# A graph network layer with a sort of its edges: iotas, weight layout and the lanes of late sort steps moved between engines, and the order of the first gathers changed

## What was changed

GpSimd writes the iotas as floats and the two bf16 halves of the edge numbers (partition, and column plus 1) directly, fills in another order, and prepares only the three-way bf16 split of one bias, loaded with one output channel per partition; TensorE transposes it and ScalarE scales it into place. ScalarE lays out the other weights, ahead of the square root of the layer norm. VectorE makes the unit vectors, after the eighth step. In the 26 late steps ScalarE makes all five lanes as sign(iota - lane + 0.5), a step function, summed in a PSUM bank of its own; at the end ScalarE copies the sum, and TensorE multiplies it with a matrix of differences, which turns steps into one-hot lanes, onto the bank of the first 8 steps. GpSimd gathers the records of the second group before the node rows of the first.

```diff
-KS_ACT = 3
+KS_ACT = 5
...
         @block.gpsimd
...
+            g_.iota(iota_f[:], pattern=[[1, 256]], base=0, channel_multiplier=0,
+                    allow_small_or_imprecise_dtypes=True).then_inc(s_pool_const, 1)
...
+            g_.memset(bin_reset, 1.0).then_inc(s_reset, 1)
...
+            g_.iota(halves_of_edge[:, :, 0], pattern=[[0, EC]], base=0, channel_multiplier=1,
+                    allow_small_or_imprecise_dtypes=True).then_inc(s_pool_const, 1)
+            g_.iota(halves_of_edge[:, :, 1], pattern=[[1, EC]], base=1, channel_multiplier=0,
+                    allow_small_or_imprecise_dtypes=True).then_inc(s_pool_const, 1)
...
-            pool.wait_ge(s_unit, 1)
-            link(g_.tensor_tensor(nrm[:, 3, :], nrm[:, 2, :], nrm[:, 0, :], ALU.mult))
...
-            for part, (first, odd) in enumerate(((0, 0), (2 * C, 0), (0, 1), (2 * C, 1))):
-                g_.tensor_copy(wf2[:, part, :], wf2_raw[:, first + odd:first + 2 * C:2])
...
             gather_rec(0, 0, 0, 0)
+            gather_rec(1, 1, 0, 0)
             for b in range(2):
                 pool.wait_ge(s_tabst[b], 32 * (NC // 2))
             gather_xg(0, 0, 0, 0)
-            gather_rec(1, 1, 0, 0)
...
         @block.scalar
...
             nc.scalar.activation(nrm[:, 1, :], nrm[:, 0, :], ACT.Sqrt).then_inc(s_sqrt, 1)
+            act.wait_ge(s_win, 16 * 7)
+            for part, (first, odd) in enumerate(((0, 0), (2 * C, 0), (0, 1), (2 * C, 1))):
+                nc.scalar.copy(wf2[:, part, :], wf2_raw[:, first + odd:first + 2 * C:2])
...
+                nc.scalar.mul(w1[:, kind, odd, :], w1_raw[:, kind, odd, :], float(scale * both))
+            nc.scalar.mul(w2[:], w2_raw[:], float(1.0 / np.sqrt(float(C))))
             act.wait_ge(s_stats, 1)
...
+            act.wait_ge(s_bf2T, 1)
+            act.wait_ge(s_zeros, 2)
+            for part, of in enumerate((0, 2, 1, 3)):
+                ins = nc.scalar.activation(bf2_split[0:12, part, :], ps[0:12, 2, 256:384], ACT.Copy,
+                                           scale=group[:, of:of + 1])
+            ins.then_inc(s_wprep, 1)
             act.wait_ge(s_lane, 1)
...
+            def lane_step(j, b):
                 act.wait_ge(s_invmm, FULL + j - 1)
-                nc.scalar.activation(lane_oh[:, b, 0:KS_ACT, :], lane_abs[:, b, :, :], ACT.Relu, bias=1.0,
-                                     scale=-1.0).then_inc(s_laneoh, 1)
+                for k in range(KS):
+                    ins = nc.scalar.activation(lane_oh[:, b, k, :], iota_f[0:P, 0:128], ACT.Sign,
+                                               bias=lane_half[:, bass.ds(KS * (FULL + j) + k, 1)])
+                ins.then_inc(s_laneoh, 1)
...
+            act.wait_ge(s_invmm, STEPS)
+            nc.scalar.copy(idx_f[:], ps[:, 1, 0:2 * WIDE]).then_inc(s_steps, 1)
...
         @block.vector
...
-            dve.wait_ge(s_pool_const, 4)
-            link(v.tensor_copy(part_f[:], part_i[:]))
-            link(v.tensor_copy(iota_f[:], iota_i[:]))
-            edge_halves = edge_w[:].bitcast(BF16).rearrange("p (k w) -> p k w", w=2)
-            v.tensor_scalar(slot_i[:, 0, :], edge_i[:], 127, None, ALU.bitwise_and)
...
+            dve.wait_ge(s_pool_const, 1)
             dve.wait_ge(s_srcin, 32)
...
             twos(dve, FULL, lambda s, b, n: tile_step(s, b, n, 0))
+            dve.wait_ge(s_sqrt, 1)
+            link(v.reciprocal(nrm[:, 2, :], nrm[:, 1, :]))
+            link(v.tensor_tensor(nrm[:, 3, :], nrm[:, 2, :], nrm[:, 0, :], ALU.mult))
...
+            v.tensor_tensor(rec_all[:, :, R_U:R_U + 3], ev[:], nrm[:, 2, :].unsqueeze(2).broadcast_to([P, EC, 3]),
+                            ALU.mult).then_inc(s_recv, 1)
...
-            dve.wait_ge(s_invmm, STEPS)
-            link(v.tensor_reduce(idx_f[:], ps[:, 1, 0:2 * WIDE].rearrange("p (t w) -> p t w", w=2), AX.X, ALU.add))
-            v.tensor_scalar(idx_all[:, 0:WIDE], idx_f[:], -127.0, 0.0, ALU.add, ALU.max).then_inc(s_idx, 1)
+            dve.wait_ge(s_slots, 1)
+            parts = ps[:, 3, 0:2 * WIDE].rearrange("p (t w) -> p w t", w=2)
+            link(v.tensor_copy(idx_f[:, 0:WIDE], parts[:, 1, :]))
+            v.scalar_tensor_tensor(idx_all[:, 0:WIDE], parts[:, 0, :], float(EC), idx_f[:, 0:WIDE],
+                                   ALU.mult, ALU.add).then_inc(s_idx, 1)
...
         @block.tensor
...
+                bank = 1 if lanes_of_act else 3
...
+            pe.wait_ge(s_bf2, 1)
+            nc.tensor.transpose(ps[0:12, 2, 256:384], bf2_parts[:].rearrange("c j g -> c (j g)"), ident[:]).then_inc(s_bf2T, 1)
...
+            pe.wait_ge(s_steps, 1)
+            mm(ps[:, 3, 0:2 * WIDE], step_diff[:], idx_f[:], start=False, stop=True).then_inc(s_slots, 1)
```

More of the change, by code:

```diff
@@ L118, in build @@
         sum_tab = nc.dram_tensor("sum_tab", [N + CAP, D], F32).ap()
-        iota_i = sb("iota_i", [128, 256], I32)
         iota_f = sb("iota_f", [128, 256])
-        edge_i = sb("edge_i", [P, EC], I32)
         edge_w = sb("edge_w", [P, EC])
-        part_i = sb("part_i", [128, 1], I32)
         part_f = sb("part_f", [128, 1])
@@ L139, in build @@
         wf2 = sb("wf2", [C, 4, C])
-        bf2_raw = sb("bf2_raw", [3, 4 * C])
-        bf2_rest = sb("bf2_rest", [3, 4 * C])
-        bf2_parts = sb("bf2_parts", [3, 3, 4 * C], BF16)
+        bf2_raw = sb("bf2_raw", [C, 4])
+        bf2_rest = sb("bf2_rest", [C, 2, 4])
+        bf2_b = sb("bf2_b", [C, 3, 4], BF16)
+        bf2_parts = sb("bf2_parts", [C, 3, 4])
+        group = sb("group", [12, 4])
+        step_diff = sb("step_diff", [128, 128])
         bf2_split = sb("bf2_split", [128, 4, C], BF16)
@@ L180, in build @@
         lane_f = sb("lane_f", [P, EC])
-        lane_neg = sb("lane_neg", [P, EC])
+        lane_half = sb("lane_half", [P, EC])
         tile_f = sb("tile_f", [P, EC])
@@ L184, in build @@
         cnt_i = sb("cnt_i", [P, NB], I32)
-        shared = sb("shared", [128, EC * (REC + 4 + 3) + KS * (128 + 2 * WIDE) + 2 * KS_ACT * 128])
+        shared = sb("shared", [128, EC * (REC + 4 + 3) + KS * (128 + 2 * WIDE)])
         early = carve(shared)
@@ L193, in build @@
         lane_oh = early(P, [2, KS, 128], BF16)
-        lane_abs = early(P, [2, KS_ACT, 128])
         tile_oh = early(P, [2, KS, WIDE])
         idx_all = sb("idx_all", [128, SLOTCOLS], U32)
-        idx_f = sb("idx_f", [128, WIDE])
+        idx_f = sb("idx_f", [128, 2 * WIDE])
         cum_b = sb("cum_b", [NB, 1])
@@ L275, in build @@
         s_wf1in = sem("s_wf1in")
-        s_unit = sem("s_unit")
         s_rowtot = sem("s_rowtot")
@@ L280, in build @@
         s_lane = sem("s_lane")
-        s_labs = sem("s_labs")
+        s_bf2 = sem("s_bf2")
+        s_bf2T = sem("s_bf2T")
+        s_recw = sem("s_recw")
+        s_steps = sem("s_steps")
+        s_slots = sem("s_slots")
         s_laneoh = sem("s_laneoh")
@@ L405, in _ @@
             sp.dma_start(wf2_raw[:], wf2_in[:, 0:4 * C]).then_inc(s_win, 16)
-            for r in range(3):
-                sp.dma_start(bf2_raw[r:r + 1, :], bf2_in[0:4 * C].rearrange("(a n) -> a n", a=1)).then_inc(s_win, 16)
+            sp.dma_start(bf2_raw[:].rearrange("c (h o) -> c h o", o=2),
+                         bf2_in[0:4 * C].rearrange("(h c o) -> c h o", h=2, o=2)).then_inc(s_win, 16)
             sp.dma_start(w1_raw[:, 0, :, :], w1s_in.rearrange("(f t) c -> f t c", t=2)).then_inc(s_win, 16)
@@ L422, in _ @@
             sp.wait_ge(s_recf, 1)
+            sp.wait_ge(s_recw, 1)
             sp.wait_ge(s_recv, 1)
@@ L470, in _ @@
         def _(pool):
[L471 to L493, removed]
             pc = [0]
@@ L504, in _ @@
             g_ = nc.gpsimd
+            halves_of_edge = edge_w[:].bitcast(BF16).rearrange("p (k w) -> p k w", w=2)
+            g_.iota(iota_f[:], pattern=[[1, 256]], base=0, channel_multiplier=0,
+                    allow_small_or_imprecise_dtypes=True).then_inc(s_pool_const, 1)
+            g_.iota(part_f[:], pattern=[[1, 1]], base=0, channel_multiplier=1,
+                    allow_small_or_imprecise_dtypes=True).then_inc(s_pool_const, 1)
+            g_.memset(bin_reset, 1.0).then_inc(s_reset, 1)
@@ new lines, in _ @@
+            pool.wait_ge(s_reset, 1)
+            g_.memset(bin_reset[:, :, 0:1], 0.0).then_inc(s_reset, 1)
+            g_.iota(halves_of_edge[:, :, 0], pattern=[[0, EC]], base=0, channel_multiplier=1,
+                    allow_small_or_imprecise_dtypes=True).then_inc(s_pool_const, 1)
+            g_.iota(halves_of_edge[:, :, 1], pattern=[[1, EC]], base=1, channel_multiplier=0,
+                    allow_small_or_imprecise_dtypes=True).then_inc(s_pool_const, 1)
+            g_.memset(ident[:], 0.0).then_inc(s_pool_const, 1)
@@ new lines, in _ @@
+            g_.memset(tri[:], 1.0).then_inc(s_pool_const, 1)
+            g_.memset(ones[:], 1.0).then_inc(s_pool_const, 1)
+            g_.memset(ones3[:], 1.0).then_inc(s_pool_const, 1)
+            pool.wait_ge(s_pool_const, 8)
+            g_.affine_select(out=ident[:], in_=ident[:], compare_op=ALU.not_equal, fill=1.0, base=0,
```

(112 more changed lines are left out.)

## The computation

```python
# x = x + gnn(layernorm(x), idx_i=src, idx_j=dst, ...); x = x + experts(layernorm(x))
xs = x[:, :C] @ (W_in2f_s / np.sqrt(C))
xv = jnp.einsum('nci,cf->nfi', x[:, C:].reshape(n, C, 3), W_in2f_v) / np.sqrt(C)
sj, vj = xs[idx_j], xv[idx_j]
u = r_ij / jnp.linalg.norm(r_ij, axis=-1, keepdims=True)
...
h = shifted_softplus(f_ij @ Wf1 + bf1)
W = (h @ Wf2 + bf2) * rcut_ij[:, None]
m_s = s2 * W[:, :2 * F]
m_v = (v2.reshape(e, 2 * F, 3) * W[:, 2 * F:4 * F, None]).reshape(e, 6 * F)
...
agg = jax.ops.segment_sum(x_ij, idx_i, num_segments=n)
```

## The kernel as it stood

| what | value |
|---|---|
| median of 3 runs | 950.92 us |
| the profiled execution: its own time | 949.47 us |
| its span in the profile | 947.7 us |
| VectorE (DVE) busy | 704.0 us, 74% |
| TensorE (PE) busy | 786.2 us, 83% |
| ScalarE (ACT) busy | 417.5 us, 44% |
| GpSimd (POOL) busy | 527.5 us, 56% |

### Profiler output for the unedited kernel

The page is one execution under the profiler, slowest core; times in us unless marked ns, Lnnn a source line. Parts: engine busy times, 40 slices in busy tenths (PEclk is TensorE's granted clock), DMA queues, the critical chain, the costliest instruction groups (busy, mean ns, idle before and its releaser), DMA issues.

```text
span 947.7 us, 15430 instructions
## 1 busy us (share of the span) xinstructions
PE 786.2 (83%) x3840; PEld 418.9 (44%) x3840; DVE 704.0 (74%) x2078; ACT 417.5 (44%) x1067; POOL 527.5 (56%) x538
## 2 busy tenths in 40 slices
PE   0485519999999999999999999999783399999992
PEld 0462214444444444444444444447582356655650
DVE  9999919999999999999999999995616312221210
ACT  0358715565555655556555665553350012222120
POOL 4620057777777777777777777710000247777762
PEclk9999959999999999999999999999955589999997
DMA  9129513334333433334333343421230148998876
GB/s 208 52 76 273 190 51 97 104 111 116 97 95 104 110 112 96 96 104 112 111 95 96 105 112 110 102 50 34 65 116 4 54 126 213 218 226 220 218 173 149
DMA packets 55625, 113.69 MB, mean 120 GB/s; under 512 B 11646, under 2 KB 24146, under 8 KB 55261
## 3 DMA queue, kind: packets, MB, share of 16 engines
q0 software_dynamic: 31472, 72.02, 30.7%
q1 hardware_dynamic: 23567, 41.09, 15.0%
q10 hardware_dynamic: 552, 0.17, 0.1%
HBM read 87.36 MB, written 23.82 MB: 117 GB/s over the span
## 4 chain that ended last, share of the span: by engine, by line
DVE 44%; PE 21%; issue 17%; DMA 6%; POOL 5%; DVEq 4%; ACT 1%; POOLq 0%
DVE work L971 6%; DVE work L983 5%; DVE shared L979 5%; DVE work L977 5%; DMA sum_tab<-shared,sidx 5%; DVE region L1004 5%; PE ps L1435 4%; PE ps L1420 3%; POOL sum_tab L607 3%; DVE shared L933 3%; DVE shared L974 2%; DVE shared L990 2%; PE ps L1289 2%; PE ps L1275 2%; DVE shared L931 2%
## 5 line engine op out<-in xcount | busy, mean ns | idle before, releaser
L558 POOL DMA_INDIRECT shared<-node_tab,work x185 | 177.0, 957 | 60.4 <-issue 55.2
L1289 PE MATMUL ps<-shared,onehot 128*64 128x256 f32 x1480 | 200.6, 391 | 12.0 <-ACT shared L729 9.1
L1275 PE MATMUL ps<-wf,work 128*128 128x512 f32 x370 | 204.7, 635 | 6.0 <-DVE work L957 5.5
L729 ACT ACTIVATE shared<-shared,work 128x128 f32<-128x128 f32 x555 | 176.7, 390 | 70.2 <-DVE shared L974 70.2
L548 POOL DMA_INDIRECT work<-edge_tab,idx x144 | 146.7, 1019 | 55.3 <-issue 30.5
L1289 PEld LDWEIGHTS ps<-shared,onehot 128*64 128x64 f32 x1480 | 93.8, 136 | 155.3 <-issue 126.8
L594 POOL DMA_INDIRECT shared<-y_tab,eidx x48 | 48.2, 1005 | 146.7 <-DVE eidx L1152 129.0
L1004 DVE TENSOR_TENSOR region<-region,ps 128x512 f32 x185 | 127.9, 692 | 0.4 <-DVE region L1004 0.4
L979 DVE TENSOR_TENSOR shared<-ps,shared 128x384 f32<-128x384 f32 x185 | 104.2, 564 | 0.0
L607 POOL DMA_INDIRECT sum_tab<-shared,sidx x48 | 77.4, 1613 | 41.8 <-DMA sum_tab<-shared,sidx 19.2
L548 POOL DMA_INDIRECT work<-edge_tab,idx_all x41 | 44.0, 1074 | 79.6 <-DVE idx_all L947 67.4
(11 more groups left out here) (232 smaller groups left out, 1210.4 us busy)
## 6 DMA issues: line engine op xcount, KB each, us to landing
we<-in_L_ffn_w_dram SPq DMA_DIRECT2D x32, 512.0 KB, 6.1
region<-zero SPq DMA_DIRECT2D x1, 5120.0 KB, 31.7
shared<-node_tab,work POOLq DMA_INDIRECT x185, 3.6
out_dram<-sum_tab SPq DMA_DIRECT2D x1, 2500.0 KB, 9.6
edge_tab<-shared SPq DMA_DIRECT2D x1, 2380.0 KB
work<-edge_tab,idx POOLq DMA_INDIRECT x144, 2.4
x<-in_x_dram SPq DMA_DIRECT2D x1, 2240.0 KB
node_tab<-tab_sb SPq DMA_DIRECT2D x10, 224.0 KB
```

What stands on the lines that cost most here:

```text
L558: nc.gpsimd.indirect_dma_start(xg[:, slot, :, :].rearrange("p a c -> p (a c)"), None, node_tab, bass.IndirectOffsetOnAxis(ap=rec_u[:, m4, ...
L729: ins = nc.scalar.activation(msg[:, t, 5 + i, :], msg[:, t, 8, :], ACT.Copy, scale=rec[:, m4, t, R_U + i:R_U + i + 1])
L1275: mm(ps[:, t % 2, :], h[:, b, 128 * t:128 * t + 128], wf2[:].rearrange("p g c -> p (g c)"), start=True, stop=False)
L1289: ins = mm(ps[COLS * half:COLS * half + COLS, 2 + t, 256 * part:256 * part + 256], lanes, msg[:, t, 4 * half + 2 * part:4 * half + 2 * par ...
```

## Forecast, written ahead of the run

The prediction took VectorE's instruction order to set the time of the first 141 us, up to the sort's end and first gather. Terms: 5 + 4.5 - 1.5 + 3.5 = 11.5 us, 950.9 to about 939.5 us, range 934.5 to 945.5.

## On the chip

The edit saved 1.6% of the run time.

The changed kernel takes 936.25 us (median of 4 runs, 935.43 to 937.74) against 951.08 us before (4 runs, 950.73 to 955.26): ratio 0.9836, 95% interval 0.9806 to 0.9866. Beside the later experiments it was timed once more: 938.43 against 950.22 us, ratio 0.988, interval 0.9864 to 0.9897. The gain is thus 12 to 15 us. The profiled execution spans 934.5 us (before 947.7).

What follows compares the result with a forecast made beforehand.

Steps and rivals of the forecast that it cites:

- Head: Start of the kernel: work leaves VectorE, bn_stats moves from 22.76 to 16 to 18 us; about 5 us kept.
- Late steps: The sort's 26 late steps, recurring every 1.83 us before: about 0.2 us saved each, 4.5 us after some start-up.
- ScalarE's pace: In the late steps ScalarE, not VectorE, sets the time: five Sign operations take 1.6 to 1.65 us per step.
- start-up: At the late steps, an unspecified loss that lowers their saving from 5 to 4.5 us.
- End: End of the sort: one reduction becomes a ScalarE copy, a float matmul and a copy; about 1.5 us more.
- Gathers: First gathers: records first fill GpSimd's 4.35 us before the first node gather; order ends 3 to 4 us sooner, taken 3.5.
- The way to a slower kernel: Late steps: Sign needs twice the distance activation's time, steps take 3.3 us, kernel about 982 us; slower given 0.03.

## Afterwards

### Why the prediction held in total, and where its terms missed

The main cause of the measured gain is the late part of the sort: with Sign on ScalarE, two operations per step leave VectorE, and a step recurs every 1.46 us instead of 1.83. With ScalarE's three and VectorE's two lanes put back alone in the changed kernel the steps returned to 1.83 us and the path to the first gather grew by 8.0 us net of the shorter end; the kernel took 942.95 us, where the whole change took 936.25 in one set of runs and 938.43 in another. The second cause is the order of the first gathers, records of the second group ahead of the node rows of the first: alone in the kernel before it took 5.2 us off (950.22 to 944.99; interval 3.1 to 8.3). The kernel's total of 936.25 us lay 3.3 us below the 939.5 that were predicted, within the range, but the total hides misses in opposite directions, and that they partly cancel is luck.

- Head (the stretch up to the sum of the edges' slots), forecast 5 us kept where the slots are summed: this step failed. Statistics of the layer norm started at 17.71 instead of 22.76 us, as forecast, and the layer norm's shift was ready 7.5 us earlier; but the slot sum was read only 2.3 us earlier (44.92 against 47.26). The forecast named the copy of the edge features on ScalarE and gave it no price. Before, its 3 us ran while VectorE was late anyway; after, ScalarE waited 4.10 us for the features to land (30.16 us) and copied for 3.03, ahead of the first normalisation, and TensorE needs the first two normalised blocks before it has summed the slots. With that copy and its wait moved behind the second block of nodes, the slot sum was read at 40.40 us and the kernel took 932.49 us. From the slot sum to the end of the eight first steps the changed kernel took 21.0 us instead of 22.6, which brought the head to 3.9 us.
- Late steps, forecast 4.5 us: measured 6.1. The mechanism was right, the term of ScalarE's pace was mis-sized. I took 0.33 us for each of five Sign operations, from three in 0.99 us, where the last one's full length counts in; in a long row 20 take 5.93 us, and the step is 1.46 instead of 1.6 us. So 26 steps save 9.6 us and not 5. The start-up was mis-sized the other way, at 0.7 us: the late steps take 42.99 us, of which 26 steps of 1.46 are 38.0, so 5.0 us go to the start-up, against 1.5 before (49.05 less 26 steps of 1.83). The unit vectors alone hold VectorE from 65.92 to 69.19 us, and nothing hid them, as VectorE's five tiles keep the same pace as ScalarE's five lanes.
- End (from the last step of the sort to the first gather), forecast 1.5 us more: measured 1.37.
- Gathers, forecast 3.5 us of the 4.35 us that GpSimd stood before its first gather of node rows: measured 4.9, and 5.1 with the order alone. The gap closed entirely, and the second group's records came 11.3 us after the first gather instead of 20.4; VectorE's first product then waited for the node rows. Only 3.0 us of it returned when the order was undone in the changed kernel, as GpSimd stood 2.22 us there; the other 2 us go with GpSimd's late start in the kernel before, 3.0 us after the records had landed, whose cause is not settled.
- The way to a slower kernel, Sign at twice the time of the distance activation: it did not happen. One takes 385 ns on average against 392 of the activation before, and no table is loaded between 18.95 and 109.44 us.

The head varies: among four profiles with the same code up to the slot sum, the features landed at 28.8 to 30.3 us and the sum was read at 43.6 to 45.9 us. The landing is one part of it; TensorE's first half of the slot sum is the other, with 3.06 us in one profile of the changed kernel, 3.90 in the second and 4.33 with the old gather order, for a cause that is not shown. The whole change measured 14.8 us in one set and 11.8 in another: its own median rose by 2.2 us, of which 1.0 us lies in the head of the two profiles, and the median of the kernel before fell by 0.9.

### What to carry to other kernels

An engine that gains time hands it on only as far as the next engine in the chain lets it: before pricing a shorter head, list what the consumer does first in its own program order, and when its loads land. Here one copy and the wait for its load, hidden before, kept 4.5 us. Price a row of small operations by start-to-start spacing in a long row, not by the length of a short group. And look at the gaps in the issue order of gathers: work that needs no landed data, put ahead of work that does, filled 4.35 us at no cost.

### What the runs showed of the hardware that was not expected

In the changed kernel GpSimd stands beside VectorE, and in the kernel before it looks as if VectorE had stood beside GpSimd: its cast of 256 elements took 5.72 us, where one of 170 elements took 0.25 a little later, and ended at 7.74 us, just behind the last of a row of fills before GpSimd waits for a semaphore. No run takes that cast by itself, so its cause is not shown. The long fill, from the timeline of GpSimd in the kernel before:

```profile
4.68 2.92 POOL L485 MEMSET work<- 125x3400 f32 x1
```

The timeline of the changed kernel, both engines:

```profile
5.65 3.70 DVE L878 TENSOR_TENSOR region<-bucketf,iota_f 125x3400 f32<-125x3400 f32 x1
5.92 3.58 POOL L500 TENSOR_SCALAR_AFFINE_SELECT ident<-ident 128x128 f32<-128x128 f32 x1 [0.16 <-POOL ones L498]
...
9.39 7.24 DVE L882 TENSOR_TENSOR_SCAN region<-work,region 125x3400 f32<-125x3400 f32 x1
9.47 7.25 POOL L503 TENSOR_SCALAR_AFFINE_SELECT tri<-tri 125x125 f32<-125x125 f32 x1
```

The two selections took 0.29 us each in the kernel before, where VectorE ran no such operation beside them; now each lasts until VectorE's operation with two SBUF inputs is over. The Trainium skill, page "SBUF — State Buffer", section "Who interferes with whom", says that the two engines share one pair of ports as an exclusive lock, which a VectorE operation with two SBUF inputs holds against a GpSimd operation that reads SBUF. The trace agrees, with the 7.25 us of the selection beside the 7.24 of the scan. VectorE seems to lose time by the same pairing: the 20 slot operations, with two SBUF inputs too, take 391 ns each now that GpSimd is idle beside them, against 588 on average before, beside GpSimd's work on the weights. As VectorE then waits 9.42 us for the slot sum, these 4 us do not show in the time.
